# Cross attention loop: output products paired in odd slots, keys, values and shifts in other slots

## The chip, the cores and the metric

The kernel runs on one core of a Trainium2 chip. The metric is device time in microseconds of one execution, the median of several runs.

## The reference

A decoder of two layers over x (16 batches x 56 tokens x 128), with a context of 16 x 1500 x 128. Each layer adds self attention, cross attention over the context and a mixture of experts to x. The part that the change touches is the cross attention of the first layer (16 heads of width 8):

```python
def _L0_xattn_ref(Q, K, V, W_q, b_q, W_k, b_k, W_v, b_v, W_o, b_o):
    q = _split_heads(Q @ W_q.T + b_q)
    k = _split_heads(K @ W_k.T + b_k)
    v = _split_heads(V @ W_v.T + b_v)
    scores = jnp.einsum('bhqd,bhkd->bhqk', q, k) / jnp.sqrt(jnp.float32(D_K))
    probs = jax.nn.softmax(scores, axis=-1)
    ctx = jnp.einsum('bhqk,bhkd->bhqd', probs, v)
    ...
    return ctx @ W_o.T + b_o
```

Here Q is the normalised x, and K and V are both the context.

## The kernel before

The program is written by hand for the five engines, with semaphores. This part handles 16 batches one after the other. TensorE's `cross` (line 610) runs over 12 slots for each batch b; a slot is one key tile of 125 of the 1500 positions. Heads go in 8 pairs (XG). The order of TensorE's work in a slot is the order in the code, and each of the other engines has its own loop over the same slots.

- `scores` (line 588): 8 bf16 products of stacked keys `KS` with stacked queries `QS` into two banks of PSUM, banks 0 and 1 in even slots, 2 and 3 in odd ones. The keys and queries are each split into three bf16 parts that are stacked on 96 rows, with a row 96 for the softmax shift.
- `exponentials` (ScalarE, line 1051) turns them into `PX`, one of two buffers by the slot's parity.
- `outputs` (line 597): 8 f32 products of values `VX` with `PX`, in column tiles of 32, added up in bank 4. In slot kt they are those of slot kt - 1. Those of slot 11 come behind the scores of the next batch's slot 0.
- `first_scores` (line 567): two in each slot, bf16 products of 96 rows by 500 positions, three slots ahead (AHEAD), from which VectorE takes maxima (`maximum`, line 1371). 24 of them make up a batch; one needs the maximum two before it. First scores of third n wait for its stacked keys: thirds 0, 1 and 2 of batch b + 2 are first read in slot 9 of batch b and in slots 1 and 5 of batch b + 1.
- `project_k` (line 556) makes a third (500 positions) of the keys of batch b + 2 in slots 0, 3 and 6, and `project_v` (line 561) a third of the values of batch b + 1 in slots 1, 4 and 7. Both, and `shift_row` in slots 9 and 10, write bank 7 and so wait for each other's evictions by ScalarE (`take_k` 1027, `take_v` 1036, `take_shift` 1041). In a slot these come behind the outputs.
- The keys' way: ScalarE evicts them as `kp[:, n, 0]` (bf16) and `kf` (f32), GpSimd makes the other two parts (`split_k`, line 295, three subtractions), SyncE stores the third to `k_parts` in DRAM (`store_third`, line 362), waits for that to land, and brings it back in three DMAs in stacked form (`stack_third`, line 369). SyncE's order for each batch (line 394) is: store 0, stack 0, store 1, context of batch b + 3, stack 1, store 2, stack 2. The context load (`load_ctx`, line 356) waits for the last values of the batch before.
- In the last two batches no keys are made, and in the last no first scores, values and shifts; instead parts of the next stage (`turned`, `heads_turned`, `heads_projected`) lie in its slots 1, 6 and 8.

All of it lies in one arena of SBUF, handed out by `take`.

Of the kernel before, what the change touches and what calls it, by code (L numbers as in the profile page):

```python
# [15 lines left out]
XG = HEADS // 2  # L16
XQ = 2 * S
# [21 lines left out]
AHEAD = 3  # L39
K_AT, V_AT, SHIFT_AT = (0, 3, 6), (1, 4, 7), (9, 10)  # L40

# [23 lines left out]
def decoder_kernel(nc, x, ctx_t, ctx_first, mask, consts, rows, cols, a_wq, a_wk, a_wv, a_wo,  # L65
# [6 lines left out]
    with ctx:  # L72
# [32 lines left out]

        ARENA = 31400 + 1536
        arena = sb("arena", [128, ARENA])
# [30 lines left out]

        kf, kr, kp = take(THIRDS, KC), take(KC), take(THIRDS, 3, KC, dt=bf16)
        KS = [take(XG, SK, dt=bf16)]  # L140
        PX = [take(XG, XQ) for _ in range(2)]
        MX, CM, CB = take(XG, THIRDS), take(XG), take(XG, dt=bf16)
# [152 lines left out]
        def split_k(engine, ops, b, n):  # L295

            at = THIRDS * b + n + 1
            engine.wait_ge(cross_kf, at)
            if not (isinstance(at, int) and at == 1):
                engine.wait_ge(cross_k3, at - 1)  # L300
            ops.tensor_tensor(kr, kf[:, n, :], kp[:, n, 0, :], ALU.subtract).then_inc(cross_r1, 1)  # L301
            ops.tensor_tensor(kp[:, n, 1, :], kf[:, n, :], kp[:, n, 0, :], ALU.subtract).then_inc(cross_k2, 1)  # L302
            engine.wait_ge(cross_r1, at)
            engine.wait_ge(cross_k2, at)
            ops.tensor_tensor(kp[:, n, 2, :], kr, kp[:, n, 1, :], ALU.subtract).then_inc(cross_k3, 1)  # L305

# [123 lines left out]
        def _(pe):  # L430
# [157 lines left out]
            def scores(b, u, kt):  # L588

                if kt == 0:  # L590
                    pe.wait_ge(cross_shifted, 2 * b + 2)
                for h in range(XG):
                    ins = mm(ps[0:KN, 2 * (kt % 2) + h // 4, (h % 4) * XQ:(h % 4 + 1) * XQ],
                             KS[u][0:SHIFT + 1, h, kt * KN:(kt + 1) * KN], QS[0:SHIFT + 1, b, h, :])
                ins.then_inc(cross_scores, 1)

            def outputs(b, u, kt):
# [5 lines left out]
                for h in range(XG):  # L603

                    ins = mm(ps[32 * (h % 4):32 * (h % 4) + 32, 4, (h // 4) * XQ:(h // 4 + 1) * XQ],
                             VX[u][0:KN, kt, h * VW:h * VW + 32], PX[kt % 2][0:KN, h, :],
                             start=kt == 0 and h < 4, stop=kt == KT - 1, skip_group_check=True)
                ins.then_inc(cross_pv, 1)

            def cross(turn, u, next_too=True, second_too=True):  # L610

                b = 2 * turn + u
                for kt in range(KT):
                    if kt > 0:
                        scores(b, u, kt)
                    for ahead, q in first_items(kt):
                        if next_too if ahead == 1 else second_too:
                            first_scores(b + ahead, (u + ahead) % 2, q)
                    if kt > 0:
                        outputs(b, u, kt - 1)  # L620
                    if second_too and kt in K_AT:
                        n = K_AT.index(kt)
                        if n:
                            pe.wait_ge(cross_v, THIRDS * (b + 1) + n)
                        project_k(turn + 1, u, n)
                    if next_too and kt in V_AT:
                        n = V_AT.index(kt)
                        if second_too:
                            pe.wait_ge(cross_kf, THIRDS * (b + 2) + n + 1)
# [3 lines left out]
                    if next_too and kt in SHIFT_AT:  # L633
                        half = SHIFT_AT.index(kt)
                        if half == 0:
                            pe.wait_ge(cross_v, THIRDS * (b + 2))
                        shift_row(b + 1, half)
                    if not next_too:
                        if kt == 1:
# [299 lines left out]
        def _(act):  # L939
# [111 lines left out]
            def exponentials(b, kt):  # L1051
                act.wait_ge(cross_scores, KT * b + kt + 1)
                nc.scalar.activation(PX[kt % 2][0:KN].rearrange("p (a h) q -> p a (h q)", a=2),  # L1053
                                     ps[0:KN, 2 * (kt % 2):2 * (kt % 2) + 2, 0:4 * XQ],
# [815 lines left out]
```

## Time and profile before

| | us |
|---|---|
| median of 3 runs | 1018.98 (1016.54 to 1020.26) |
| profiled execution | 1021.64 |
| its span, from first to last instruction | 1019.8 |
| TensorE busy in the span | 873.3 (86%) |
| VectorE, ScalarE, GpSimd busy | 564.7, 484.4, 284.7 |
| cross attention loop in the span | about 208 to 614 |
| SyncE's stores to `k_parts`, each | 375 KB, 5.9 to landing (median of 48) |

Busy time counts what an engine executes; waits name the engine or transfer whose signal came last before an instruction. The chain of waits follows the work that ended last back to the start. A start in a timeline row is counted from the start of the span.

### The profile page before, as it was taken

The numbers are of one execution on the slowest core, as the hardware profiler recorded it, in microseconds if no ns is written. First come the engines' busy times: TensorE is split into PE (matmuls) and PEld (weight loads), VectorE is DVE, ScalarE is ACT, GpSimd is POOL, SyncE is SP. The second block draws the span as 40 slices with busy tenths as digits, with TensorE's granted clock in tenths as the row PEclk, the third lists the DMA queues.
The fourth block names the chain that finished last, engine by engine and source line by source line (L and its number), as shares of the span: only waits on it lengthen the run. The fifth ranks groups of instructions, "written<-read, shape, count | busy, mean of one in ns | idle before, by whom it ended". The sixth has DMA issues, their size and how long they took to land.

```text
span 1019.8 us, 26786 instructions
## 1 busy us (share of the span) xinstructions
PE 873.3 (86%) x10592; PEld 666.2 (65%) x10592; DVE 564.7 (55%) x1222; ACT 484.4 (48%) x732; POOL 284.7 (28%) x228
## 2 busy tenths in 40 slices
PE   6878755859999999999999998887858888965998
PEld 4777653336666666666666677775647877854688
DVE  2446335626566666666666635665777566424535
ACT  3475545126666666666666675543420232130232
POOL 3032220313333333333333301111324344430000
PEclk9999976559999999999999999998998999985999
DMA  9000004756788888888888707000000000000000
GB/s 303 7 0 0 1 1 127 141 117 141 163 167 168 167 170 168 167 168 164 165 166 171 134 3 247 0 1 21 1 2 1 2 0 0 1 1 21 1 2 18
DMA packets 71735, 84.06 MB, mean 82 GB/s; under 512 B 4733, under 2 KB 65157, under 8 KB 71685
## 3 DMA queue, kind: packets, MB, share of 16 engines
q1 hardware_dynamic: 71686, 83.39, 37.1%
q8 instruction: 34, 0.56, 0.2%
q14 instruction: 15, 0.11, 0.0%
HBM read 64.46 MB, written 18.91 MB: 82 GB/s over the span
## 4 chain that ended last, share of the span: by engine, by line
PE 46%; DMA 18%; issue 11%; DVE 9%; ACT 6%; POOL 5%; SPq 4%; POOLq 0%; DVEq 0%; ACTq 0%
PE ps L232 43%; DMA k_parts<-arena 11%; DMA arena<-k_parts 5%; SPq L379 3%; PE ps L436 3%; ACT arena L941 2%; DVE arena L1646 2%; POOL arena L1298 1%; ACT QS L959 1%; DVE XN L1535 1%; DMA arena<-in_ctx_t 1%; POOL rstd L286 1%; DMA X<-in_x 1%; POOL arena L305 1%; POOL arena L301 1%
## 5 line engine op out<-in xcount | busy, mean ns | idle before, releaser
L232 PE MATMUL ps<-arena 125*32 125x112 f32 (+10 forms) x6512 | 368.8, 265 | 34.0 <-ACT arena L941 12.1
L232 PEld LDWEIGHTS ps<-arena 125*32 125x32 f32 (+5 forms) x6512 | 279.3, 135 | 128.3 <-issue 98.9
L1373 DVE TENSOR_REDUCE arena<-ps 112x1 f32<-112x500 f32 x384 | 242.7, 674 | 172.6 <-PE ps L232 172.6
L941 ACT ACTIVATE arena<-ps 128x1024 f32<-128x1024 f32 (+8 forms) x157 | 111.2, 719 | 279.5 <-PE ps L232 186.2
L1053 ACT ACTIVATE arena<-ps 125x896 f32<-125x896 f32 x192 | 176.0, 917 | 42.8 <-PE ps L232 41.9
L232 PE MATMUL ps<-arena,QS 96*112 96x500 bf16 (+2 forms) x704 | 144.8, 330 | 12.7 <-DMA arena<-k_parts 7.4
L232 PEld LDWEIGHTS ps<-QS,arena 97*125 97x125 bf16 x1536 | 111.3, 139 | 38.4 <-issue 35.1
L232 PE MATMUL ps<-QS,arena 97*125 (+1 forms) x1536 | 125.6, 225 | 0.7 <-ACT QS L941 0.7
L301 POOL TENSOR_TENSOR arena<-arena 128x500 f32<-128x500 f32 x45 | 51.2, 1137 | 264.0 <-ACT arena L1034 264.0
L232 PEld LDWEIGHTS ps<-arena,QS 96*112 (+3 forms) x704 | 61.2, 142 | 42.3 <-issue 18.4
L436 PE MATMUL ps<-CT,arena 128*128 128x128 f32 x312 | 47.0, 296 | 34.4 <-DVE arena L1345 8.7
L286 POOL TENSOR_TENSOR rstd<-vr,CT 128x2 f32<-128x2 f32 x24 | 16.8, 699 | 207.0 <-DVE vr L277 207.0
L232 PE MATMUL ps<-arena,XWK 128*128 128x500 f32 x96 | 56.4, 671 | 19.3 <-DMA arena<-in_ctx_t 9.4
L1033 ACT ACTIVATE arena<-ps,PC 128x500 bf16<-128x500 f32 x48 | 32.5, 677 | 69.1 <-PE ps L232 69.1
L436 PEld LDWEIGHTS ps<-CT,arena 128*128 128x128 f32 x312 | 38.0, 152 | 39.0 <-DVE arena L1345 9.2
L232 PE MATMUL ps<-XWV,arena 128*125 128x128 f32 x384 | 57.7, 296 | 1.4 <-ACT arena L1034 1.4
L232 PEld LDWEIGHTS ps<-XWV,arena 128*125 128x125 f32 x384 | 48.8, 198 | 11.1 <-ACT arena L1034 8.1
L232 PE MATMUL ps<-XNT,arena 128*128 128x128 f32 (+1 forms) x384 | 49.9, 294 | 4.0 <-DVE X L1680 2.0
L305 POOL TENSOR_TENSOR arena<-arena 128x500 bf16<-128x500 f32 x45 | 51.1, 1135 | 6.4
L232 PEld LDWEIGHTS ps<-XNT,arena 128*128 128x128 f32 (+1 forms) x384 | 47.8, 197 | 6.7 <-issue 2.5
L1646 DVE TENSOR_TENSOR arena<-ps,CT 128x1024 f32<-128x1024 f32 x32 | 38.0, 1220 | 24.0 <-PE ps L232 23.9
L302 POOL TENSOR_TENSOR arena<-arena 128x500 bf16<-128x500 f32 x45 | 51.1, 1135 | 0.0
(157 smaller groups left out, 814.2 us busy)
## 6 DMA issues: line engine op xcount, KB each, us to landing
k_parts<-arena SPq DMA_DIRECT2D x48, 375.0 KB, 5.9
arena<-k_parts SPq DMA_DIRECT2D x48, 375.0 KB, 5.1
arena<-in_ctx_t SPq DMA_DIRECT2D x16, 750.0 KB, 5.0
arena<-k_parts SPq DMA_DIRECT2D x48, 250.0 KB, 5.7
arena<-k_parts SPq DMA_DIRECT2D x48, 125.0 KB, 5.8
arena<-in_l_w SPq DMA_DIRECT2D x1, 2048.0 KB, 13.2
FW<-in_f_w SPq DMA_DIRECT2D x1, 1024.0 KB, 6.7
arena<-in_a_wq SPq DMA_DIRECT2D x1, 512.0 KB, 4.8
```

What stands on the lines that cost most here:

```text
L232: return nc.tensor.matmul(o, lhsT, rhs, start=start, stop=stop, **kw)
L286: nc.gpsimd.tensor_tensor(rstd[:, :], vr[:, :], CT[:, C_MHALF:C_MHALF + 2], ALU.pow)\
L301: ops.tensor_tensor(kr, kf[:, n, :], kp[:, n, 0, :], ALU.subtract).then_inc(cross_r1, 1)
L302: ops.tensor_tensor(kp[:, n, 1, :], kf[:, n, :], kp[:, n, 0, :], ALU.subtract).then_inc(cross_k2, 1)
L305: ops.tensor_tensor(kp[:, n, 2, :], kr, kp[:, n, 1, :], ALU.subtract).then_inc(cross_k3, 1)
L379: sp.dma_start(KS[u][at:at + rows_, :, lo:lo + KC], k_scratch[u, 0:run, :, lo:lo + KC].rearrange("c (r g) n -> (c r) g n", g=XG))\
L436: ins = nc.tensor.transpose(dst[:, j * TILE:(j + 1) * TILE], src, ident)
L941: return nc.scalar.activation(dst, src, ACT.Copy, **kw)
L1033: nc.scalar.activation(kp[:, n, 0, :], ps[:, 7, 0:KC], ACT.Identity, bias=bias)
L1053: nc.scalar.activation(PX[kt % 2][0:KN].rearrange("p (a h) q -> p a (h q)", a=2), ps[0:KN, 2 * (kt % 2):2 * (kt % 2) + 2, 0:4 * XQ], ACT.E ...
L1373: nc.vector.tensor_reduce(MX[0:XQ, q % XG, q // XG:q // XG + 1], ps[0:XQ, 5 + q % 2, 0:KC], AX.X, ALU.max)\
L1646: return nc.vector.tensor_tensor(into[:, u, :].rearrange("p (j n) -> p j n", n=TILE), bank(u, k, 2).rearrange("p (j n) -> p j n", n=TILE), ...
```

## The change

- Two slots' outputs are done together: in odd slots, those of slots kt - 2 and kt - 1; slot 1 has those of slot 0 alone, and those of slot 11 still stand behind the scores of the next batch's slot 0. They now stand at the end of the slot, behind keys, values and shift.
- `PX` has three buffers. Ahead of the scores of odd slots from 3 on, TensorE waits for the exponentials of two slots before.
- Keys are made in slots 0, 4 and 8, values in 2, 6 and 7; shifts stay in 9 and 10. The waits for evictions of bank 7 follow the new order: keys of third 2 wait for values of third 2, values of third 2 for values of third 1, the first shift for keys of third 2.
- `split_k` forms the first remainder in `kf` itself, copies it to bf16 as the second part, and subtracts; the buffer `kr` goes. The arena grows by 512 words.

```diff
@@ -37,7 +37,7 @@
 
 
 AHEAD = 3
-K_AT, V_AT, SHIFT_AT = (0, 3, 6), (1, 4, 7), (9, 10)
+K_AT, V_AT, SHIFT_AT = (0, 4, 8), (2, 6, 7), (9, 10)
 
 
 
@@ -103,7 +103,7 @@
         mask8 = sb("mask8", [128, PAIRS], mybir.dt.uint8)
 
 
-        ARENA = 31400 + 1536
+        ARENA = 31400 + 1536 + 512
         arena = sb("arena", [128, ARENA])
         place = [0]
 
@@ -136,9 +136,9 @@
 
         place[0] = work
 
-        kf, kr, kp = take(THIRDS, KC), take(KC), take(THIRDS, 3, KC, dt=bf16)
+        kf, kp = take(THIRDS, KC), take(THIRDS, 3, KC, dt=bf16)
         KS = [take(XG, SK, dt=bf16)]
-        PX = [take(XG, XQ) for _ in range(2)]
+        PX = [take(XG, XQ) for _ in range(3)]
         MX, CM, CB = take(XG, THIRDS), take(XG), take(XG, dt=bf16)
         assert place[0] <= q_work, (place[0], q_work)
         place[0] = q_work
@@ -298,11 +298,12 @@
             engine.wait_ge(cross_kf, at)
             if not (isinstance(at, int) and at == 1):
                 engine.wait_ge(cross_k3, at - 1)
-            ops.tensor_tensor(kr, kf[:, n, :], kp[:, n, 0, :], ALU.subtract).then_inc(cross_r1, 1)
-            ops.tensor_tensor(kp[:, n, 1, :], kf[:, n, :], kp[:, n, 0, :], ALU.subtract).then_inc(cross_k2, 1)
+            ops.tensor_tensor(kf[:, n, :], kf[:, n, :], kp[:, n, 0, :], ALU.subtract).then_inc(cross_r1, 1)
             engine.wait_ge(cross_r1, at)
+            apart(engine)
+            ops.tensor_copy(kp[:, n, 1, :], kf[:, n, :]).then_inc(cross_k2, 1)
             engine.wait_ge(cross_k2, at)
-            ops.tensor_tensor(kp[:, n, 2, :], kr, kp[:, n, 1, :], ALU.subtract).then_inc(cross_k3, 1)
+            ops.tensor_tensor(kp[:, n, 2, :], kf[:, n, :], kp[:, n, 1, :], ALU.subtract).then_inc(cross_k3, 1)
 
 
         N2 = PAIRS // 2
@@ -589,6 +590,8 @@
 
                 if kt == 0:
                     pe.wait_ge(cross_shifted, 2 * b + 2)
+                elif kt % 2 == 1 and kt > 1:
+                    pe.wait_ge(cross_probs, KT * b + kt - 1)
                 for h in range(XG):
                     ins = mm(ps[0:KN, 2 * (kt % 2) + h // 4, (h % 4) * XQ:(h % 4 + 1) * XQ],
                              KS[u][0:SHIFT + 1, h, kt * KN:(kt + 1) * KN], QS[0:SHIFT + 1, b, h, :])
@@ -603,7 +606,7 @@
                 for h in range(XG):
 
                     ins = mm(ps[32 * (h % 4):32 * (h % 4) + 32, 4, (h // 4) * XQ:(h // 4 + 1) * XQ],
-                             VX[u][0:KN, kt, h * VW:h * VW + 32], PX[kt % 2][0:KN, h, :],
+                             VX[u][0:KN, kt, h * VW:h * VW + 32], PX[kt % 3][0:KN, h, :],
                              start=kt == 0 and h < 4, stop=kt == KT - 1, skip_group_check=True)
                 ins.then_inc(cross_pv, 1)
 
@@ -616,25 +619,31 @@
                     for ahead, q in first_items(kt):
                         if next_too if ahead == 1 else second_too:
                             first_scores(b + ahead, (u + ahead) % 2, q)
-                    if kt > 0:
-                        outputs(b, u, kt - 1)
                     if second_too and kt in K_AT:
                         n = K_AT.index(kt)
                         if n:
-                            pe.wait_ge(cross_v, THIRDS * (b + 1) + n)
+                            pe.wait_ge(cross_v, THIRDS * (b + 1) + (n if n == 1 else THIRDS))
                         project_k(turn + 1, u, n)
                     if next_too and kt in V_AT:
                         n = V_AT.index(kt)
-                        if second_too:
+                        if n == THIRDS - 1:
+                            pe.wait_ge(cross_v, THIRDS * (b + 1) + n)
+                        elif second_too:
                             pe.wait_ge(cross_kf, THIRDS * (b + 2) + n + 1)
                         elif n:
                             pe.wait_ge(cross_v, THIRDS * (b + 1) + n)
                         project_v(b + 1, 1 - u, n)
                     if next_too and kt in SHIFT_AT:
                         half = SHIFT_AT.index(kt)
-                        if half == 0:
+                        if half == 0 and second_too:
+                            pe.wait_ge(cross_kf, THIRDS * (b + 3))
+                        elif half == 0:
                             pe.wait_ge(cross_v, THIRDS * (b + 2))
                         shift_row(b + 1, half)
+                    if kt % 2 == 1:
+                        if kt > 1:
+                            outputs(b, u, kt - 2)
+                        outputs(b, u, kt - 1)
                     if not next_too:
                         if kt == 1:
                             turned(0)
@@ -1050,7 +1059,7 @@
 
             def exponentials(b, kt):
                 act.wait_ge(cross_scores, KT * b + kt + 1)
-                nc.scalar.activation(PX[kt % 2][0:KN].rearrange("p (a h) q -> p a (h q)", a=2),
+                nc.scalar.activation(PX[kt % 3][0:KN].rearrange("p (a h) q -> p a (h q)", a=2),
                                      ps[0:KN, 2 * (kt % 2):2 * (kt % 2) + 2, 0:4 * XQ],
                                      ACT.Exp, scale=XD ** -0.5).then_inc(cross_probs, 1)
```

## Rows read from the trace of the kernel before

**Rows 1.** waits, 247.63 to 577.58, TensorE: us in total, times, longest us
```profile
PE ps L232 <- DMA arena<-k_parts: 7.2, 12, 1.2
```

**Rows 2.** waits, 247.63 to 577.58, SyncE's DMA queue
```profile
SPq L263 <- DMA k_parts<-arena: 163.7, 39, 8.8
```

**Rows 3.** windows: us, busy (instructions) by engine, clock, DMA share, GB/s
```profile
247.63:553.50 305.87, 298.23 (x4202) 204.91 (x4201) 185.50 (x313) 206.59 (x288) 121.14 (x108) 1.00 0.81 166
577.58:593.38 15.80, 15.50 (x233) 11.10 (x231) 10.71 (x18) 8.98 (x13) 0.00 (x0) 1.00 0.35 64
593.38:612.10 18.72, 18.54 (x370) 15.06 (x366) 5.12 (x29) 14.73 (x19) 0.35 (x1) 1.00 0.01 3
```

**Rows 4.** chain that ended last, in order of time: start us, us, what
```profile
413.28 6.43 DMA k_parts<-arena
...
421.19 5.71 DMA arena<-k_parts
...
427.15 9.26 PE ps L232 x122
```

**Rows 5.** DMA queue line 366, the store issued at 226.47
```profile
DMA to landing us min/median/max: 2.8/2.8/2.8
```

**Rows 6.** timeline, SyncE, 417 to 431.3: start us, us, line, op
```profile
417.02 0.36 SPq L360 DMA_DIRECT2D arena<-in_ctx_t  x1
...
421.99 0.43 SPq L366 DMA_DIRECT2D k_parts<-arena  x1
...
431.13 0.37 SPq L366 DMA_DIRECT2D k_parts<-arena  x1
```

**Rows 7.** DMA queue line 366, the store issued at 421.99
```profile
DMA to landing us min/median/max: 6.1/6.1/6.1
```

**Rows 8.** line 379, stack 0, issues at 411.8 and 412.5
```profile
DMA to landing us min/median/max: 5.6/5.8/6.0
```

**Rows 9.** DMA queue line 366, the store issued at 431.13
```profile
DMA to landing us min/median/max: 5.1/5.1/5.1
```

**Rows 10.** line 379, stack 2, issues at 428.9 and 429.6
```profile
DMA to landing us min/median/max: 5.7/5.8/5.9
```

**Rows 11.** timeline, TensorE, slots 2 and 3: outputs, scores, first scores, outputs
```profile
404.63 0.59 PE L232 MATMUL ps<-arena 125*32 125x112 f32 x16
405.15 0.67 PE L232 MATMUL ps<-QS,arena 97*125 x8
405.65 0.61 PE L232 MATMUL ps<-arena,QS 96*112 96x500 bf16 x2
406.19 0.59 PE L232 MATMUL ps<-arena 125*32 125x112 f32 x16
```

**Rows 12.** timeline, TensorE, slots 0 and 1: first scores, keys, scores
```profile
424.60 0.63 PE L232 MATMUL ps<-arena,QS 96*112 96x500 bf16 x2
425.07 1.00 PE L232 MATMUL ps<-arena,XWK 128*128 128x500 f32 x2
425.91 0.61 PE L232 MATMUL ps<-QS,arena 97*125 x8
```

**Rows 13.** timeline, ScalarE: second eviction of these keys
```profile
426.77 0.67 ACT L1034 ACTIVATE arena<-ps,PC 128x500 f32<-128x500 f32 x1
```

**Rows 14.** groups by line, 247.63 to 577.58: busy us, mean ns, idle before
```profile
L1373 DVE TENSOR_REDUCE arena<-ps 112x1 f32<-112x500 f32 x312 | 197.3, 674 | 127.7 <-PE ps L232 127.7
```

**Rows 15.** the same view and stretch, GpSimd
```profile
L302 POOL TENSOR_TENSOR arena<-arena 128x500 bf16<-128x500 f32 x39 | 44.3, 1135 | 0.0
```

**Rows 16.** line 1240, GpSimd's copies: ns min/median/max, first and last start
```profile
L1240 POOL COPY arena<-PO x8: 610/612/616, 571.8 to 655.4; 128x512 f32<-128x512 f32 x4, 128x512 f32 x4
```

**Rows 17.** timeline, TensorE, batch 14: first scores, shift
```profile
592.35 0.59 PE L232 MATMUL ps<-arena,QS 96*112 96x500 bf16 x2
...
594.59 0.31 PE L232 MATMUL ps<-identb,arena 112*1 112x112 bf16 x3
```

**Rows 18.** timeline, ScalarE, batch 15: an exponential
```profile
612.24 0.92 ACT L1053 ACTIVATE arena<-ps 125x896 f32<-125x896 f32 x1 [0.20 <-PE ps L232]
```

## The prediction, made before the changed kernel ran

> **What bounds the kernel now.** I read the waits first. From 247.63 to 577.58 TensorE waits for only one thing that the view names, the landing of stacked keys: 12 times, 7.2 us in all [rows 1]. SyncE in the same stretch waits 163.7 us for landings of `k_parts` stores [rows 2]. The windows view gives the pace: from the scores of one slot 1 to those of the twelfth after it 305.87 us pass, 25.49 a batch, with the granted clock at 1.00 and the DMA engines busy 0.81 of the time [rows 3]. The chain of waits shows which transfer sets it: in the batch shown, and alike in the next ones, it runs store of third 1 (413.28), stack of third 1 (last issue 421.19), then TensorE's first scores (427.15) [rows 4]. Each time this is the first-scores pair of slot 1, the first that reads third 1 of batch b+2.
>
> So a period has two clocks. One is TensorE: 25.49 less about 0.6 to 0.9 of waiting, some 24.7. The other is the ring of transfers: store, landing, three stack issues, landing, next store. Is the second a fixed latency per third, or a queue of its own? A store alone lands in 2.8 us [rows 5]. The one issued at 421.99 took 6.1 [rows 6, 7]: the stack of the third before landed at 421.19 + 5.71 = 426.90 [rows 4], so this store landed 1.2 us after it. The one at 413.28 took 6.43 while stack 0, last issued at 412.5, landed at about 418.5 [rows 4, 8]: 1.2 behind. The one at 431.13 took only 5.1, since only 4.3 us of stack 2 were left (issued 429.6, 5.9 to land) [rows 6, 9, 10]: 0.8 behind. A store thus lands about 1 us after the stack ahead of it, whenever it is issued. Then come 1.5 us to the third stack issue (413.28 + 6.43 to 421.19 [rows 4]), and 5.7 to 6.0 to the landing [rows 4, 8, 10]: 8.2 to 8.5 us from landing to landing, three per batch, and what the context load (issued at 417.02 between store 1 and stack 1 [rows 6]) adds. That makes 24.6 to 25.5 before the context load, and the period is 25.49. I take the ring to be the limit, and TensorE to be some 0.8 us faster than it.
>
> The Trainium skill, DMA: Bandwidth & Descriptors, section Queues, rings and completion order, says that one issuing engine's transfers use one ring on each DMA engine and that descriptors are consumed in ring order; by that rule an earlier or later store does not shorten the loop, which is also what the landings above show, so by it the time is that of the forecast and not that of the first rival.
>
> **The changed parts, on TensorE.** A slot without extras is scores 0.50, first scores 0.54, outputs 0.52 [rows 11]. First scores ahead of keys take 0.47 [rows 12], so about 0.08 is paid for turning to the outputs; after outputs the second half of the 0.52 is a tail (the 16 records span 0.59, one of them about 0.26, so the starts span 0.33). A second group of outputs directly behind the first should cost 0.33 to 0.44 (I take 0.36). One group less that stands alone thus saves 0.16 + 0.08 = 0.24. Groups go from 12 a batch to 7 (slots 1, 3, 5, 7, 9, 11 and the one behind the next batch's slot 0): 5 x 0.24 = 1.2 us, bounds 0.8 and 1.9. Keys, values and shifts are as many as before.
>
> Against this stand three local waits. (a) Keys of third 2 now lie in slot 8, the shift in slot 9 waits for their eviction. From the start of a key product to the end of ScalarE's second copy is 426.77 + 0.67 - 425.07 = 2.37 [rows 12, 13]; TensorE gets there after 0.84 + 0.50 + 0.47 = 1.81. Price 0.6, zero if TensorE has waited at slot 9 anyway. (b) Slots 10 and 11 have only a shift between their first scores, 1.2 us; two maxima of 674 ns each stand between them [rows 14], so the second first score of slot 11 waits 0.35. (c) Values in 6 and 7 follow each other by about 2 us, and their eviction (queued behind one exponential of 0.92) fits: 0, at most 0.3. The new wait ahead of odd scores is for an exponential two slots back, over a slot old: 0. Queued behind (a) and (b) are the pair of outputs and the next scores; ScalarE waits behind them. TensorE's period: 24.7 - 1.2 + 0.6 + 0.35 = 24.45; bounds 23.9 and 25.2. The third exponential buffer and the arena's 512 words move nothing in time.
>
> **Keys.** POOL's middle subtraction (1135 ns [rows 15]) becomes a copy. The trace has no such copy to bf16; the nearest is 611 ns f32 to f32 [rows 16]. Saved 0.52, less a semaphore wait of 0.1: 0.4, bounds 0 and 0.5. Key product to store is now 431.13 - 425.07 = 6.06 [rows 6, 12], then 5.65. Third 1 moves from slot 3 to 4, third 2 from 6 to 8; needed are they at slots 1 and 5 of the next batch, so both lose one and two slots of lead. Before, store 2 at 421.99 came right behind SyncE's third stack issue at 421.19, which takes some 0.6 [rows 4, 6]: SyncE's order (store 1, context, stack 1, store 2) set it and not its data, so part of this lead buys nothing. New path for third 2, from first scores in slot 5 to the keys in slot 8: 0.54 + 0.88 + (0.50 + 0.47 + 0.97) + (0.50 + 0.47 + 0.97 + 0.08 + 0.88) + 0.50 + 0.47 = 7.2 (0.97 for values: of the 24.7, 12 plain slots are 18.7, three keys of 0.84 [rows 12] are 2.5 and two shifts of 0.3 are 0.6, which leaves 2.9 for three values). Then 5.65 to the store, its landing L, 1.5 to the last stack issue, 5.85 to land, 0.15 to start: 20.35 + L. If L follows the stack ahead, the store is issued 13.0 us after the previous landing of its own third; the stack ahead lands some 16.8 after it, which leaves 3.8 us, so L = 4.8 and the path is 25.15, within the ring's pace. For third 1 the same gives 5.8 + 5.65 + 6.2 + 7.3 + 0.2 = 25.15, and for third 0 about 6.8 + 5.65 + 5.0 + 7.3 + 0.2 = 24.95, plus up to 0.6 for (a). So the three thirds come out even.
>
> **Steady loop.** The ring stays the limit. It gains a little: L - (what is left of the stack) was 0.8 where 4.3 us were left and 1.2 where 4.9 were, and the context load, released by values that now end sooner after store 1, is ready earlier. I take 25.2, that is 0.3 less, over 13 periods: -4 us. Bounds: -0.6 each (-8) and 0.
>
> **The ends.** In batch 14 no keys are made and third 2 of batch 15 is still waited for, so its pairs gain nothing up to slot 5, and both later values lie behind that point: +1.1. Then the shift stands directly behind the scores of slot 9: first scores to shift is 594.59 - 592.35 = 2.24, set by two maxima and two small VectorE steps [rows 17]; before, two groups of outputs and a scores lay in it, now only scores, and 0.9 of wait is left over. Batch 15 has no first scores: a slot is 1.12 (scores, 0.2 of idle, an exponential of 0.92 [rows 18]). In pairs, two exponentials and one unhidden scores make 2.55 per two slots where 2.24 stood: 5 x 0.3 = 1.5, of which the heads' turned pieces in slots 6 and 8 fill 0.5. The last outputs wait for the same exponential as before. Sum of the ends +3.0, bounds +1 and +5. The two windows together are 15.80 + 18.72 us now [rows 3]. The start, 208 to 247, hangs on the context load and on stack landings: 0. What follows the loop is only shifted.
>
> **Sum.** The profiled execution took 1021.64 with a span of 1019.8. Span: 1019.8 - 4 + 3 = 1018.8, so 1020.6 for this execution. It lies 2.7 above the median of the three shown, so the forecast against the median is 1018.98 - 1 = 1018.0. A difference under 0.5% (5.1 us) is about what a measurement of this kernel can't tell from no change.
>
> **Rivals.** *TensorE's gain comes through.* If the ring is not a floor (evenly spaced stores land sooner, the context load falls wholly into a gap), the period is TensorE's 24.4 to 24.6: -0.95 x 13 = -12, with the ends 1010. For it: a store alone takes 2.8 [rows 5], DMA is busy only 0.81. Against it: all stores seen land a fixed time behind the stack ahead. Chance 0.26.
>
> *Later keys are waited for.* If a store takes its 6.1 us however late it is issued, third 2's path is 20.35 + 6.1 = 26.45, a wait of about 2 us in slot 5 each batch: +0.95 x 13 = 12.5, with the ends 1034.5. The turn is at L = 5.15: above it the kernel is slower. For it: the queue that third 2 had ahead as slack is gone. Against it: the store at 431.13, the latest relative to its stack, was the quickest. Chance 0.17.
>
> *The ring holds, but nothing is gained in it*, or waits (a) to (c) are larger than I think and TensorE reaches 25.7; with the ends the time is 1022 to 1027. Chance 0.10, half of it beyond 0.5%.
>
> The forecast has the rest, 0.47, with its own range 1014 to 1023. Faster by over 0.5%: the first rival and a little of the forecast, 0.27. Slower: 0.17 + 0.05 + 0.01 = 0.23. Same: 0.50. The range of 8 in 10 takes in the first rival to 1008 and stops short of the second at 1029.
>
> **What would show it.** Right: periods of 25.0 to 25.4 with first scores waiting for landings in slot 5 instead of slot 1, stores of third 2 landing in 4.6 to 5.2 us and issued as soon as POOL is done, output pairs of 0.85 to 0.95. Wrong: no waits for landings at all (first rival), or store 2 at 6 us and slot 5 waiting 2 us (second), or waits for ScalarE and VectorE in slots 7, 9 and 11 above 1.1 us together.

## The result and the profile after

The changed kernel takes 1011.45 us, median of six runs (1007.99 to 1014.71), beside 1020.22 (1016.54 to 1020.85) for the kernel before on the same chip: ratio 0.992, 95% interval 0.9895 to 0.9946, some 8 us less. The forecast was 1 us less with a range from 1008 to 1029, so the time lies in the range, on the faster side that had 0.27. It lies outside the forecast's own 1014 to 1023, and 1.5 us from the first rival's 1010. Its profiled execution took 1010.13 with a span of 1008.3 (before 1021.64 and 1019.8).

The windows of the changed kernel (columns as in [rows 3]): from the scores of slot 1 of batch 1 to those of slot 1 of batch 14, on to slot 0 of batch 15, and on to the end of its last outputs.

```profile
242.66:564.49 321.83, 306.22 (x4549) 223.67 (x4548) 200.78 (x338) 223.49 (x312) 113.12 (x119) 1.00 0.81 168
564.49:587.50 23.01, 19.79 (x313) 15.88 (x312) 11.72 (x20) 12.26 (x18) 0.00 (x0) 0.93 0.24 45
587.50:602.99 15.49, 15.03 (x322) 12.30 (x318) 4.73 (x27) 11.89 (x15) 0.69 (x1) 1.00 0.01 2
```

And the last two of the kernel before, cut at the same places:

```profile
577.58:597.31 19.73, 19.41 (x313) 14.22 (x311) 11.71 (x20) 12.22 (x18) 0.00 (x0) 1.00 0.28 52
597.31:613.74 16.43, 15.78 (x323) 12.64 (x319) 4.73 (x27) 12.41 (x15) 0.70 (x1) 1.00 0.01 2
```

Thirteen periods took 329.95 us (247.63 to 577.58) and now take 321.83: 25.38 and 24.76 each, 8.1 us less in all. Batch 14 gives 3.3 back, batch 15 gains 0.9. Slot 1 of batch 1 comes 5.0 us earlier; the rest, 0.8, lies behind the loop. That makes -8.1 + 3.3 - 0.9 - 5.0 - 0.8 = -11.5, the difference of the spans. Of the 5.0, 3.3 arose ahead of everything that the change touches. Most of that is one run of 32 equal products near 151 us, in the timeline of TensorE after (first fence) and before (second); start us, busy us:

```profile
150.78 3.73 PE L232 MATMUL ps<-XNT,arena 128*96 128x128 f32 x32 [0.26 <-ACT XNT L950]
```

```profile
151.60 6.26 PE L232 MATMUL ps<-XNT,arena 128*96 128x128 f32 x32 [0.15 <-ACT XNT L941]
```

The granted clock is 1.00 in the first and 0.50 in the second (152 to 154 us). I put these 2.5 us down to single executions that differ: in the traces of all twelve other runs below, with this change or without it, the same products take 5.4 to 6.5 us at a granted clock under 0.8, so it is the changed kernel's trace that is the exception. The span's difference less 3.3 is 8.2 us, what the ratio says.

The waits of TensorE and of SyncE's queue in the loop (us in total, times, longest us), beside [rows 1, 2]:

```profile
PE ps L232 <- DMA arena<-k_parts: 9.2, 15, 1.1
PE ps L232 <- ACT arena L1043: 4.2, 12, 0.5
```

```profile
SPq L263 <- DMA k_parts<-arena: 152.3, 39, 6.1
SPq L263 <- POOL arena L306: 41.2, 35, 2.0
SPq L263 <- PE ps L232: 16.2, 12, 1.7
```

SyncE's waits in the kernel before, beside its 163.7 us for landings [rows 2]:

```profile
SPq L263 <- PE ps L232: 40.5, 12, 3.6
SPq L263 <- POOL arena L305: 12.7, 16, 1.5
```

TensorE still waits for stacked keys, a little more than before, and new is a wait for ScalarE's eviction at the first shift. SyncE waits for GpSimd at 35 of the 39 stores, where it was 16: most stores are now issued as soon as their data is there. Its waits for TensorE, which are those of the context load for its buffer, fell from 40.5 to 16.2 us. The chain in order of time, as [rows 4]:

```profile
412.76 1.15 POOL arena L306
...
413.99 4.60 DMA k_parts<-arena
...
420.09 5.56 DMA arena<-k_parts
...
425.77 6.36 PE ps L232 x103
```

Here the chain runs through third 2: its store stands 0.09 us behind the last subtraction, lands in 4.60, and the stack is there at 425.65, when TensorE stands in slot 5. TensorE around it:

```profile
424.90 0.62 PE L232 MATMUL ps<-QS,arena 97*125 x8
425.77 0.62 PE L232 MATMUL ps<-arena,QS 96*112 96x500 bf16 x2 [0.25 <-DMA arena<-k_parts]
426.32 0.98 PE L232 MATMUL ps<-arena 125*32 125x112 f32 x32
427.23 0.67 PE L232 MATMUL ps<-QS,arena 97*125 x8
...
434.13 0.62 PE L232 MATMUL ps<-arena,QS 96*112 96x500 bf16 x2
435.13 0.21 PE L232 MATMUL ps<-identb,arena 112*1 112x112 bf16 x1 [0.38 <-ACT arena L1043]
```

From scores to first scores is 0.87 where 0.45 stands without a wait; a pair of outputs takes 427.23 - 426.32 = 0.91; from first scores to shift is 1.00. Last, SyncE's queue, beside [rows 6]:

```profile
404.53 0.36 SPq L367 DMA_DIRECT2D k_parts<-arena  x1
406.81 0.36 SPq L361 DMA_DIRECT2D arena<-in_ctx_t  x1
```

The context load (line 361) is issued 2.3 us behind the store of third 1; before it was 417.02 - 413.28 = 3.7 behind [rows 4, 6]. Both are single batches; the mean of batches 4 to 12 is 1.9 (1.65 to 2.3) now and 4.1 (3.7 to 4.25) before. This store lands 0.8 us behind the stack ahead, where it was 1.2. From landing to landing, taken from the landings of the DMA queue in batches 4 to 12, third 0 takes 8.3 us on the mean in both kernels, third 2 went from 8.2 to 8.1, and third 1 from 8.8 (8.2 to 9.5) to 8.2 (8.0 to 8.45). So nearly all of the loop's gain sits in third 1, in which the context load is issued. The experiments ask whether this is so, what the pairs bring, and what ties a store to the stack ahead.

### The profile page after: what moved, and what is told of

Its sections match the earlier page's. It is cut to its first block, busy times and chain, and to the rows that moved or that the text cites. A ratio compares the mean times of both kernels' runs of the same rounds, so it can differ in the third digit from the quotient of the medians.

```text
span 1008.3 us, 26800 instructions
## 1 busy us (share of the span) xinstructions
PE 851.7 (84%) x10592; PEld 665.7 (66%) x10592; DVE 564.9 (56%) x1222; ACT 483.8 (48%) x732; POOL 262.4 (26%) x228
## 4 chain that ended last, share of the span: by engine, by line
PE 42%; DMA 20%; issue 12%; DVE 9%; POOL 7%; ACT 7%; SPq 3%; POOLq 0%; DVEq 0%; ACTq 0%
PE ps L232 39%; DMA k_parts<-arena 10%; DMA arena<-k_parts 8%; SPq L380 3%; PE ps L437 3%; ACT arena L950 2%; POOL arena L301 2%; POOL arena L306 2%; DVE arena L1655 2%; POOL arena L1307 1%; ACT QS L968 1%; DVE XN L1544 1%; ACT arena L1043 1%; POOL arena L304 1%; DMA arena<-in_ctx_t 1%
## 5 line engine op out<-in xcount | busy, mean ns | idle before, releaser
L232 PE MATMUL ps<-arena 125*32 125x112 f32 (+10 forms) x6512 | 353.4, 264 | 34.3 <-ACT arena L950 12.4
L232 PEld LDWEIGHTS ps<-arena 125*32 125x32 f32 (+5 forms) x6512 | 282.4, 135 | 98.5 <-issue 71.4
L232 PE MATMUL ps<-arena,XWK 128*128 128x500 f32 x96 | 53.9, 644 | 19.0 <-DMA arena<-in_ctx_t 9.5
L232 PEld LDWEIGHTS ps<-XWV,arena 128*125 128x125 f32 x384 | 51.3, 199 | 8.9 <-ACT arena L950 3.9
L232 PE MATMUL ps<-XWV,arena 128*125 128x128 f32 x384 | 54.6, 288 | 1.3 <-ACT arena L1043 1.3
L306 POOL TENSOR_TENSOR arena<-arena 128x500 bf16<-128x500 f32 x45 | 51.0, 1134 | 3.6
L232 PE MATMUL ps<-XNT,arena 128*128 128x128 f32 (+1 forms) x384 | 47.1, 283 | 4.1 <-DVE X L1689 2.0
L232 PEld LDWEIGHTS ps<-XNT,arena 128*128 128x128 f32 (+1 forms) x384 | 45.0, 189 | 6.6 <-issue 2.5
L1302 POOL TENSOR_TENSOR arena<-arena 128x1024 f32<-128x1024 f32 x16 | 37.4, 2353 | 21.6 <-DVE arena L1655 21.6
```

The costliest lines, as they stand in the source:

```text
L232: return nc.tensor.matmul(o, lhsT, rhs, start=start, stop=stop, **kw)
L306: ops.tensor_tensor(kp[:, n, 2, :], kf[:, n, :], kp[:, n, 1, :], ALU.subtract).then_inc(cross_k3, 1)
L1302: nc.gpsimd.tensor_tensor(into[:, u, :], into[:, u, :], other[:, u, :], ALU.add).then_inc(done, 1)
```

## Experiments

Ratios are to the kernel before, run in turn on the same chip. Chips differ (before had medians of 1020.2, 1024.2, 1017.2 and 1022.9), so ratios are compared and not times. Periods are those of one profiled execution, over 13 batches. The loops of ctx_late, ctx_mid, pairs_old_slots, part0_single and part0_early_last hold one stretch at the lower granted clock each, that of part0_early two and that of store_act four; at the 1.5 us that such a stretch costs in batch 14 of the changed kernel, one is 0.1 us of a period.

**1. The context load later.** In the changed kernel, a wait ahead of the load alone (ctx_late).

```diff
+                        sp.wait_ge(cross_scores, KT * b + 10)
                         load_ctx(b + 3, 1 - u)
```

> The changed kernel, with one wait more: SyncE issues the context load only after the scores of slot 9, some 4.6 us behind store 1, about where the kernel before had it (3.7 to 4.3), instead of 1.7 to 2.3 us behind. Nothing on the compute engines moves. Theory ring (the loop is set by the ring of stores and stacks, and the earlier context load took 0.6 to 0.8 us out of third 1's part of it): landing to landing of third 1 goes from 8.0 to 8.4 back to 8.6 to 9.3, the period from 24.7 to 25.2 to 25.5, the time up by 6 to 10 us against the changed kernel, to about that of the kernel before (ratio 0.998 to 1.003). Rival, TensorE (the period fell because output pairs save TensorE's time): the same 8 us faster than before (ratio 0.992), the load hidden as it was.

Measured: 1037.25 beside 1024.21, ratio 1.0113 (1.0081 to 1.0145), period 343.50/13 = 26.42, TensorE's waits for keys 27.1 us. SyncE's timeline:

```profile
395.42 0.44 SPq L367 DMA_DIRECT2D k_parts<-arena  x1
400.96 0.36 SPq L361 DMA_DIRECT2D arena<-in_ctx_t  x1
```

The load is 5.5 us behind the store (5.2 to 5.7 in batches 4 to 12), and the period is 1.66 us longer; stack 1 then lands 9.3 to 9.8 us behind stack 0. A step between the two was run later, with `+ 9` (ctx_mid):

> The changed kernel with the context load held back less: until the scores of slot 8 instead of slot 9, so that it is issued 3.5 to 4.2 us behind store 1, where the kernel before had it (2 in the changed kernel, 5.5 where it waited for slot 9). Theory, the load's place sets third 1's part: landing to landing 8.8 to 9.1 (it was 8.2 at 2 us, 8.9 at 4.1 in the kernel before, 9.6 at 5.5), period 25.3 to 25.5, ratio to the kernel before 0.999 to 1.004. Rival (the load hurts only when it meets the stack itself, issued 6 us behind the store, and the gain of the new slots has another cause): ratio 0.992 to 0.995.

Measured: ratio 1.0002 (0.9975 to 1.0029), period 25.50, and in SyncE's timeline a distance of 3.6 (mean of batches 4 to 12: 3.8):

```profile
392.10 0.37 SPq L367 DMA_DIRECT2D k_parts<-arena  x1
395.69 0.36 SPq L361 DMA_DIRECT2D arena<-in_ctx_t  x1
```

With everything else of the change in place and the load where it was before, the period is the old one (25.38) and the gain is gone. By the means of the distance the series is 1.9 us: 24.76, 3.8: 25.50, 5.5: 26.42. The landings in batches 4 to 12 show where the time goes. In ctx_mid store 1 itself is late: it lands 1.3 to 1.8 us behind stack 0, where 0.8 to 1.1 stand in the changed kernel, and that is nearly all of third 1's 8.9 us against 8.2. In ctx_late the store lands 0.9 to 1.1 behind, and the stack after it is late: 8.6 us from the store's landing to its own on the mean, where the changed kernel has 7.2.

**2. The same from the other side: the old kernel with other slots.** First the values of third 2 alone go to slot 5, so that the load's buffer is free earlier, then the keys of third 2 to slot 7 as well. The waits for bank 7's evictions follow, as in the change.

```diff
-K_AT, V_AT, SHIFT_AT = (0, 3, 6), (1, 4, 7), (9, 10)
+K_AT, V_AT, SHIFT_AT = (0, 3, 6), (1, 4, 5), (9, 10)   # before_v5
+K_AT, V_AT, SHIFT_AT = (0, 3, 7), (1, 4, 5), (9, 10)   # before_k7v5
```

> The kernel before with one thing moved: the last third of the values is made in slot 5 instead of 7 (the waits for evictions of bank 7 follow). No pairs, no other slots. The context load, which waits for these values, is issued right behind store 1 (0.2 to 1 us) instead of 4 us. Theory ring: third 1's landing to landing falls from 8.9 to 8.2, the period from 25.5 to 24.8 or 24.9 (TensorE itself needs 24.7), the time by 6 to 9 us: ratio 0.991 to 0.994, what the whole change brings, without a single pair. Rival, TensorE: same as before, 1.000.

Measured: 0.999 (0.9974 to 1.0006), period 25.45. Third 1 takes 8.1 to 8.5 us from landing to landing (batches 4 to 12) and TensorE waits for no keys at all, but in their place stands

```profile
PE ps L232 <- DVE arena L1385: 5.4, 12, 0.5
```

a wait of 0.5 us at the first shift each batch, with dearer slots of keys and values in a row: TensorE itself had become the limit. Moving the load alone was thus not enough. With the keys in slot 7 as well:

> The kernel before with values in slots 1, 4, 5 and keys in 0, 3, 7, nothing else. With values in 1, 4, 5 and keys in 0, 3, 6 the waits for stacked keys were gone, but the shift in slot 9 waited 0.6 us for VectorE's maxima, since three plain slots stood in a row. Keys in slot 7 give VectorE that time back. Theory ring: third 1 lands 8.2 us after third 0, the shift's wait goes, period 24.7 to 24.9, ratio 0.991 to 0.995. Rival (the loop before was at TensorE's and VectorE's pace, and keys landing sooner only uncovers it): ratio 0.998 to 1.001.

Measured: 0.9935 (0.9915 to 0.9956), period 321.73/13 = 24.75, the load 0.6 us behind store 1 (issued at 404.66 and 405.30), and one wait for keys in the whole loop, of 0.6 us. So other slots alone, which release the load early, give what the whole change gives (the intervals overlap), without pairs, third buffer or GpSimd's copy. They are not the change's own slots; those are tried without the pairs in experiment 3. With no key to wait for, 24.75 is TensorE's own pace here. Third 1 takes 8.2 us, as it does with the load 1.9 us behind.

**3. The pairs.** Taken out of the changed kernel, and put alone into the old slots.

```diff
                     if kt % 2 == 1:            # slots_single: these three lines
                         if kt > 1:             # become "if kt > 0:"
                             outputs(b, u, kt - 2)
                         outputs(b, u, kt - 1)
...
-K_AT, V_AT, SHIFT_AT = (0, 4, 8), (2, 6, 7), (9, 10)   # pairs_old_slots, with the
+K_AT, V_AT, SHIFT_AT = (0, 3, 6), (1, 4, 7), (9, 10)   # outputs ahead of keys and values
```

> The new slots without the pairs: the changed kernel, with each slot's outputs alone at its end, as before. TensorE needs its 24.7 again, plus 0 to 0.3 of local waits; the context load is released about where the changed kernel has it (1.5 to 2.5 us behind store 1). Theory, now in two parts (the context load's place takes third 1 from 8.9 back to 8.2 us and so the ring to 24.6; the pairs keep TensorE below that, and only in slots where the extras lie between them): period 24.7 to 25.0, ratio to the kernel before 0.991 to 0.996, so most of the gain without pairs. Rival, the pairs carry the gain: ratio 0.999 to 1.003.

Measured: 0.9922 (0.9902 to 0.9941), period 319.62/13 = 24.59, waits for keys 2.2 us in 6. The pairs bring nothing here.

> The output pairs alone: three exponential buffers, pairs in odd slots ahead of keys and values, GpSimd's copy; keys, values and shifts stay in the slots of the kernel before (0, 3, 6 and 1, 4, 7), and so the context load is released where it was. TensorE needs about 24.0 us a batch. Theory ring: TensorE's saving turns into waits for stacked keys, the period stays at 25.1 to 25.5, the ends cost 1 to 3 us: ratio to the kernel before 0.995 to 1.003. Rival, TensorE: the period falls to 24.2 or so and the time by 12 to 16 us (ratio 0.985).

Measured: 1.005 (1.0027 to 1.0073), period 337.74/13 = 25.98, slower than before. The waits, 250 to 560:

```profile
PE ps L232 <- DVE arena L1378: 7.3, 40, 0.2
PE ps L232 <- ACT arena L1039: 5.4, 12, 0.5
PE ps L232 <- DMA arena<-k_parts: 2.0, 2, 1.7
```

Keys are hardly waited for. With two groups of outputs gone from even slots, keys, values and first scores lie too close for VectorE's maxima and ScalarE's evictions; in slots 3, 4 and 9 the first scores take 0.93 to 1.04 us where 0.52 stands in a plain slot, and in 3 and 9 the scores 0.3 more. The pairs need the new slots, the new slots don't need the pairs.

**4. The stack made small.** From batch 2 on a stack brings 100 of its 500 positions (stack_fifth). This leaves out four fifths of the stacking, so the kernel's result is another.

```diff
-  KS[u][at:at + rows_, :, lo:lo + KC],  k_scratch[u, 0:run, :, lo:lo + KC]
+  KS[u][at:at + rows_, :, lo:hi],       k_scratch[u, 0:run, :, lo:hi]     # hi = lo + KC // 5
```

> The changed kernel, where from batch 2 on each stack brings back only the first 100 of its 500 positions (same three issues, a fifth of the bytes; the other positions keep the keys of batches 0 and 1, so the result is another). It leaves out four fifths of the stacking. Theory ring: the waits for stacked keys (11 us) go, the period falls from 24.7 to TensorE's own 23.8 to 24.0, the time by 9 to 13 us against the changed kernel, to a ratio of 0.980 to 0.984. If the stack is limited by its bytes, its last landing comes 2 to 3 us after the last issue instead of 5.8; if by latency and issue, it stays above 5 and the gain is small. Rival, TensorE is the limit already: same as the changed kernel, 0.992.

Measured: 0.9769 (0.9738 to 0.98), period 310.15/13 = 23.86, no waits for keys left. The DMA issues, 300 to 560 (count, KB each, median us to landing), first of this kernel, then the last piece of the changed one, whose stores took 4.6:

```profile
k_parts<-arena SPq DMA_DIRECT2D x33, 375.0 KB, 2.8
...
arena<-k_parts SPq DMA_DIRECT2D x33, 25.0 KB, 2.3
```

```profile
arena<-k_parts SPq DMA_DIRECT2D x32, 125.0 KB, 5.8
```

Two things follow. The ring is what holds the changed kernel's loop, since without it TensorE runs at 23.86, which is its own period with the new order and 6.0 us of waits for ScalarE at the shift in it. And the 5.8 us are the stack's bytes, not a latency: the last piece lands in 2.3 when there are few. The store, unchanged in size, takes 2.8 once the stack ahead has landed before it.

**5. The store on another queue.** Is it SyncE's queue that holds the store behind the stack? ScalarE issues it, three slots behind the key product (store_act).

```diff
-                    store_third(b + 2, u, n)          # SyncE
...
+                    if second_too and kt - 3 in K_AT: # ScalarE
+                        store_keys(b + 2, u, K_AT.index(kt - 3))
```

> The changed kernel, with the stores of the keys (from batch 2 on) issued by ScalarE, three slots behind each key product, instead of by SyncE; the stacks and the context load stay on SyncE. ScalarE pays about 0.45 us for each issue and waits little (GpSimd is done 5.65 us after the key product starts, and the place is 5.9 us behind it). Theory ring, with order in SyncE's queue as its cause: a store no longer lands behind the stack ahead of it but in 3 to 4.5 us, stacked keys arrive before TensorE asks, the period falls from 24.7 to TensorE's 24.0, the time by 7 to 10 us against the changed kernel, ratio to the kernel before 0.982 to 0.986. Rival: the DMA engines are shared all the same, the store takes from the stack what it gains, ratio 0.992 and more; or ScalarE's issue delays exponentials, 0.995.

Measured: 1.0179 (1.015 to 1.0207), period 26.79, waits for keys 24.7 us in 20 (250 to 560). The issues of SyncE, and one of ScalarE's:

```profile
405.28 1.87 SPq L380 DMA_DIRECT2D arena<-k_parts  x3
```

```profile
408.21 0.37 ACTq L1069 DMA_DIRECT2D k_parts<-arena  x1
```

This store landed after 5.0 us at 413.2; the stack ahead, last issued at 406.5 and 5.9 us on its way, at 412.4. That is 0.8 us behind, from a queue of its own, and 13 of the 15 stores of thirds 0 and 2 between 350 and 550 us land 0.6 to 1.1 behind. So SyncE's order is not what ties them. The tie is not strict either: the other two, issued at 477.91 and 532.18, 0.15 us behind the last issue of the stack ahead, landed 0.2 us before it. What is left is what both queues share, the DMA engines: their bandwidth, or the order in which they complete; these runs don't part the two. The Trainium skill, DMA: Bandwidth & Descriptors, section Queues, rings and completion order, says that a semaphore's increment is a strongly ordered write that lands only after every earlier write of its DMA engine, across queues. By that rule the store would be signalled behind the stack from either queue, which the 0.8 us agree with; the two stores that landed first were issued almost together with the stack's last piece, and no run shows whose writes were the earlier ones there. Why the kernel is slower was not taken apart: the context load now goes alongside the store (417.90 on ScalarE's queue, 418.04 on SyncE's), and third 1 takes 9.6 to 11.5 us from landing to landing; stores can also wait for ScalarE's turn.

The same with single outputs in batch 15 (store_act_last):

> As store_act, and in the last batch (which has no first scores, values or shifts) outputs are done one slot at a time, as before. The prediction put the pairs' cost there at 1.5 us, less 0.5 that other work fills. Theory: 1 us less than store_act, slot pairs of 2.24 us instead of 2.55 in that batch. Rival: no difference.

Measured: 1.0215 (1.0187 to 1.0243), with a granted clock of 0.918 over the profiled execution beside 0.934. Its interval overlaps that of the run before; it settles nothing on the last batch.

**6. A shorter path.** The first bf16 part is stored as soon as ScalarE has made it, and the stack's last 16 rows, which need only this part, are issued ahead of the wait for the two others (part0_early); the same with single outputs in every slot (part0_single), and in batch 15 alone (part0_early_last).

```diff
+                    store_first_part(b + 2, u, n)
                     store_third(b + 2, u, n)        # now parts 1 and 2 only
+                    stack_last_rows(b + 2, u, n)
                     ...
                     stack_third(b + 2, u, n)        # now two of its three DMAs
```

> The changed kernel with less in the ring: the first of the three parts is stored by itself ahead of the other two, and the stack's third transfer (125 KB, which needs the first part alone) is issued before the wait for the other parts' landing, in the gap that the DMA engines have there. Store and stack that remain in the ring are 250 and 625 KB with two issues instead of 375 and 750 with three. Theory ring: about 0.35 us less store, 0.75 less stack, so 7.1 to 7.5 from landing to landing, 21.3 to 22.5 a batch: the waits for stacked keys go, the period is TensorE's 23.9 to 24.1, ratio to the kernel before 0.980 to 0.985. Rival (the DMA engines' total work is the limit, not its order): 0.992 as the changed kernel.

> The same early first part, without output pairs (each slot's outputs alone, as in slots_single). TensorE's own period is 24.4 to 24.6 there, and it waited only 2 us for stacked keys, so it has little to gain: ratio 0.990 to 0.993. Theory: the pairs save TensorE 0.5 us a batch, which shows only once the ring is out of the way, so this is 5 to 8 us slower than part0_early. Rival, pairs are worth nothing: no difference.

> As part0_early, and in the last batch outputs are done one slot at a time. Theory: 1 us less than part0_early by the profile's stretch of the last batch (15.5 to 14.3 or so), within what the medians can tell. Rival: no difference or more time, since pairs save TensorE there too.

Measured, in this order: 0.9861 (0.9827 to 0.9895), 0.9889 (0.9858 to 0.9919) and 0.9854 (0.9821 to 0.9887); periods 24.97, 24.85 and 24.75. The three intervals overlap. The first and third end about where the changed kernel's begins (0.9895), so a gain of some 5 us over the change may be there, less than was expected, but it is not shown: the two were not run side by side, and the periods don't show it. Thirds 0 and 2 take 7.3 to 7.9 us from landing to landing, but the context load now stands right ahead of the main part of stack 1, which takes 9.4 to 10.5:

```profile
410.10 0.36 SPq L362 DMA_DIRECT2D arena<-in_ctx_t  x1
410.57 1.22 SPq L394 DMA_DIRECT2D arena<-k_parts  x2
```

The last batch is settled by these. Windows over it, with pairs (first) and with single outputs:

```profile
586.53:602.02 15.49, 15.11 (x330) 12.36 (x322) 4.72 (x27) 12.45 (x16) 0.70 (x1) 1.00 0.02 3
```

```profile
583.30:599.73 16.43, 15.86 (x331) 12.72 (x322) 4.72 (x27) 12.95 (x16) 0.70 (x1) 1.00 0.01 3
```

These are the changed kernel's 15.49 and the old one's 16.43: pairs save 0.94 us there. (Both windows are cut 0.6 us early at either end, which leaves their lengths as they are.)

## Why the prediction was right and where it was wrong

That the time lies in the range says little for the sum. The forecast of -1 us had its own 1014 to 1023, and 1011.45 is outside it; the wider range holds it because it took in a rival. Without the 3.3 us that are no effect of the change, the span fell by 8.2: the loop gave 8.1 where 4 was said, the ends cost 2.3 where 3.0 was said, and 2.5 us (1.7 ahead, 0.8 behind) came where nothing was said.

**What bounds the loop** was right. The ring of store, landing, three issues and landing sets the pace: the small stack frees it, and TensorE still waits for keys after the change, in 13 of 15 cases in slot 5, as stated. TensorE's own 24.7 in the old slots was right too: before_k7v5, with next to no waits for keys, runs at 24.75.

**The size of the ring's gain** was wrong, and it is the step that moved the time. I put 0.3 us a period on it, -4 in all, with -8 as the bound; it is 0.62 and -8.1, just beyond. The text had the cause, the context load "ready earlier", and gave it next to nothing. Experiments 1 and 2 show that it is the gain: the load moved back by about 2 us takes 0.74 a batch, and other slots without the rest give 24.75. The thirds come out even, as said, but at 24.6 to 24.8 and not at 25.15.

**The reason behind "a store lands about 1 us after the stack ahead"** was only half right. The fact held: 0.8 to 1.1 behind in batches 4 to 12 of the changed kernel (0.6 to 1.3 before), also for third 2, whose L came to 4.4 to 4.9 against 4.8. That its cause is the order in one engine's ring, as I drew it from the Trainium skill's rule, is contradicted by experiment 5. Nor is the distance the same wherever other transfers stand: 1.3 to 1.8 in ctx_mid. The second rival, a store that takes 6.1 us however late it is issued, is out: 4.60 in the chain above.

**The pairs' saving on TensorE** was right as a price, 0.90 to 0.91 for a pair against 0.88. Its period was put at 24.45, with bounds of 23.9 and 25.2, and is 23.86. The saving itself was nearly right: with single outputs it is 24.59 - 2.2/13 = 24.42, without either of the local waits (a) and (b). So pairs save 0.56 on balance, and 1.36 before the shift's wait of 6.0/13 = 0.46 and the 0.34 of (b) are taken off, against 1.2. What was too high is the starting point: 24.7 is the pace of the old slots, and the new ones have 24.42. As the ring holds, neither shows in the time, which is why slots_single is as fast. The first rival had the time nearly right (1010). Of its conditions one came true in part, the context load that falls into a better place; what it drew from them did not, since TensorE still waits 9.2 us for keys and does not set the pace.

**The local waits** were right in two of three: (a) from the first scores of slot 9 to the shift 1.00 in the timeline above where 0.43 to 0.47 stands without a wait, so 0.55 against 0.6; (b) slot 11's first scores take 0.86 where 0.52 stood, 0.34 against 0.35. (c) can't be told from other work.

**Key product to store** was right: 5.58 to 5.67 against 5.65. GpSimd's copy takes 599 ns where 611 had been taken, with the wait ahead of it that had been guessed at 0.1 and is 0.2 (7.7 us in 39):

```profile
L304 POOL CAST arena<-arena 128x500 bf16<-128x500 f32 x39 | 23.4, 599 | 7.7 <-POOL arena L301 7.7
```

**The ends** came to +2.3, against +3.0, by two errors against each other. Batch 14 cost 3.3 where 2.0 had been forecast. TensorE's timeline there:

```profile
573.64 0.63 PE L232 MATMUL ps<-arena,QS 96*112 96x500 bf16 x2 [1.74 <-DMA arena<-k_parts]
...
575.11 0.98 PE L232 MATMUL ps<-QS,arena 97*125 97x112 bf16 x8
...
576.71 1.92 PE L232 MATMUL ps<-XWV,arena 128*125 128x128 f32 x8
...
579.01 0.59 PE L232 MATMUL ps<-arena,QS 96*112 96x500 bf16 x2
579.43 1.04 PE L232 MATMUL ps<-XWV,arena 128*125 128x128 f32 x8
...
584.06 0.21 PE L232 MATMUL ps<-identb,arena 112*1 112x112 bf16 x1 [1.20 <-DVE arena L1392]
```

The last wait for keys is there (1.74), the wait at the shift too (1.20 against 0.9), and then a term that I did not have: from the scores of slot 6 to the first scores of slot 7 pass 579.01 - 575.11 = 3.90 us, in the kernel with single outputs (less its group of outputs) 2.42. The values' eight products take 1.92 here, the next 1.04. That is 1.5 us of a lower clock (last section) and accounts for the 1.3 that are too many. It belongs to this execution rather than to the change: ctx_late has the same code here and passes 605.33 - 603.07 = 2.26 us between the same two places. In batch 15 the forecast had the wrong sign: +1.0 for the pairs, -0.94 measured. The step that failed is "two exponentials and one unhidden scores make 2.55 per two slots". The first outputs of a pair need only the older exponential, so they run while ScalarE still works on the newer one, and a pair of slots takes about 2.2 (593.12 - 590.97 = 2.15 below), no more than before. Nearly all of the 0.94 lies in slots 6 to 8, where the pieces of the next stage stand that were to fill 0.5: in TensorE's timelines 598.54 - 595.32 = 3.22 us pass from the scores of slot 6 to those of slot 9, where 609.35 - 605.22 = 4.13 passed before. The rows of two pairs:

```profile
590.97 1.08 PE L232 MATMUL ps<-QS,arena 97*125 97x112 bf16 x16
591.98 1.21 PE L232 MATMUL ps<-arena 125*32 125x112 f32 x32
593.12 1.13 PE L232 MATMUL ps<-QS,arena 97*125 97x112 bf16 x16
```

**The start** was put at 0. In the spans it is 5.0 us, of which 3.3 lie ahead of the change and are no effect of it. The other 1.7, mostly in batch 0, were not tried by a run of their own.

## What to carry to other kernels

When a loop is held by a ring of transfers, look first at what else is issued into it and when: here a large load that slid by 2 us between a store and the stack behind it was worth 0.7 us a batch, and 0.56 us a batch less of TensorE's own time, on the engine that seemed busy, were worth nothing. Put such a load close behind the transfer ahead (0.65 and 1.9 us gave the same here), by moving the work that frees its buffer, and then check that the moved work finds room, since before_v5 only traded one wait for another. And price a removed instruction on the engine that the loop waits for.

## What the runs showed that I had not expected

- The price of a 750 KB load's place: 1.9 us later behind the store costs 0.74 a batch, 3.6 later 1.66. In the first case the store that is still in flight lands late, in the second the stack after it.
- A store issued from another engine's queue still landed 0.8 us behind the stack of SyncE's queue, and only 2.8 us were needed where no large stack was ahead.
- After the 1.74 us in which TensorE waited in batch 14, the granted clock fell to the lower of its levels (1.2 of 2.4 GHz), fully so in the window from 576 to 578: the windows view has 0.82, 0.50 and 0.83 where 1.00 stands around them.

```profile
574.00:576.00 2.00, 2.00 (x43) 1.63 (x42) 1.26 (x2) 0.00 (x0) 0.00 (x0) 0.82 0.00 0
576.00:578.00 2.00, 2.00 (x10) 1.72 (x10) 1.26 (x2) 0.92 (x1) 0.00 (x0) 0.50 0.03 8
578.00:580.00 2.00, 2.00 (x19) 1.82 (x19) 0.58 (x1) 1.34 (x2) 0.00 (x0) 0.83 0.00 0
```

slots_single waited in the same place for 0.86 us and kept 1.00. But ctx_late waited there for longer than the changed kernel, 1.84 us, and kept it too:

```profile
601.60 0.63 PE L232 MATMUL ps<-arena,QS 96*112 96x500 bf16 x2 [1.84 <-DMA arena<-k_parts]
```

```profile
602.00:604.00 2.00, 2.00 (x44) 1.56 (x43) 1.27 (x3) 0.22 (x1) 0.00 (x0) 1.00 0.00 0
604.00:606.00 2.00, 2.00 (x21) 1.73 (x20) 1.51 (x3) 1.62 (x3) 0.00 (x0) 1.00 0.03 8
```

And in part0_early the clock fell after a wait of only 1.23 us (494.60). So the length of the wait alone does not decide it; what does stays open.
